# Offsets of a chunk convolved and cut two half steps earlier, their transfers ahead of the strips, the first ones issued by two engines

## The chip, the cores and the metric

The kernel runs on the 8 cores of one Trainium2 chip: two dies of four cores each. A core has a matrix engine (PE, with PEld for its weight loads), a vector engine (DVE), a scalar engine (ACT), GpSimd (POOL) and SyncE (SP), which here only issues transfers. The engines run side by side and meet through semaphores. The metric is the time of the slowest core in device microseconds; less is better. Each core does one image's half of the output channels (4 images, 2 halves of 64 channels); no core talks to another.

## The reference

```python
x = _L0_conv_ref(x, ...)   # only the last 32x32 patch changes: up to 4 rounds of attention, stopped by an F test
# the second layer, on x [4, 128, 128, 128]:
xd = relu(group_norm(conv1x1(x, w1), g1, b1))          # 32 channels
offset1 = conv3x3(xd, w_off)                           # 18 channels: dy and dx of 9 taps
# deform_conv(xd, offset1, w_def):
py = gy + ky + dy
px = gx + kx + dx
y0 = jnp.floor(py)
x0 = jnp.floor(px)
sampled = corner(y0, x0, wy0 * wx0) + corner(y0, x0 + 1, wy0 * wx1) + corner(y0 + 1, x0, wy1 * wx0) + corner(y0 + 1, x0 + 1, wy1 * wx1)
out1 = jnp.einsum('bckhw,ock->bohw', sampled, w.reshape(w.shape[0], C, K * K))
out = out1 + xd
out = relu(group_norm(conv1x1(out, w3), g3, b3)) + x
```

So after the first layer and the first group norm, every pixel of the 32 channels of `xd` needs 18 offsets from a 3x3 convolution, and each of the 9 taps takes a bilinear sample at its own offset.

## The kernel before, in words

`phase1` streams x, does the attention of the last patch and the first group norm (about the first 165 us of the profile). `phase2` does all of the deformable convolution (165 us to about 545 us), `phase3` is a fallback that runs only if some offset is larger than one pixel, and `phase4` does the last group norm and stores the result.

`phase2` walks down the image in 8 chunks of 16 rows (`CHUNKS`, called t or T here, 0 to 7). A chunk has 9 taps; `s` counts taps over the whole image (72), and k is the tap in its chunk. The program of PE and of ACT is a loop over `STEPS` = 48 half steps n, six to a chunk: a row of three taps (`u` = n // 2) is sampled in two half steps. One half step on PE is: `offsets(s)` for one or two later taps, `add_taps(n - 2)` (the nine-tap convolution of what was sampled two half steps ago, into `ps_sum`), whatever side work `uses(n)` names, and `sample(n)` (104 or 120 small matmuls of `planes` and `xT` into `ps_v`). All engines run their own program in order, so the order of these calls is the order of the work.

The path of the offsets of chunk T is this:

- `("conv", 0), T` among the side work: PE convolves `shifted` (rows of `xd`, loaded by `load_shifted(T)`) into the one bank `ps_side`; ACT's `drain` copies it to `x36`, which the trace shows as `x`.
- `cut(T, stage)` on POOL: four instructions split `x36` into three bf16 parts, `cuts`. They stand behind POOL's `positive(s)` (`hatp`) of two successive taps, and after the first of these DVE does `reach(T)`, a maximum over `x36` for the fallback.
- `place_cuts(T)`: eight transfers move the parts from `cuts` to the rows of `pxd` (4) and of `pyd` (4), all issued by SP. They wait for `cut_step`.
- `offsets(s)` on PE: spreads the x and y offset of tap s from `pxd` and `pyd` to `ps_d` and `ps_y`. For the first tap of a chunk it waits until all eight transfers have landed (`px_loaded`). PE runs `offsets` four to six taps ahead of the sampling; the first tap of chunk T comes in half step n = 6T - 3.
- From there ACT (`distance`, `fall`), DVE (`triangle`, `weigh`) and POOL (`positive`) make the weights `planes`, which `sample` reads.

The other work on SP's queue: `load_strips(T)` loads the rows of `xd` that chunk T samples into one of three sets of `xw`, and waits until the chunk that last used the set has been added up (`sums_ready`, by `add_up(T - 3)` behind tap 5 of chunk T - 2). Then come the loads of x for the end (`xres`). The side bank `ps_side` is also used by `("h", 0)` and `("h", 1)`, the last 1x1 convolution of a finished chunk.

Where the convolution of the offsets stands is set by these numbers:

```python
CONV_STEP = lambda t: 0 if t else 1      # conv of chunk t + 1 in half step 6t + this
CUT_AT = {5: (0, 1), 6: (2, 3)}          # stages of cut(t + 1) behind these taps of chunk t
CUT_LATER = lambda t: 0 if t else 1      # one tap later in chunk 0
REACH_AT = 5
```

Of the kernel before, what the change touches and what calls it, by code (L numbers as in the profile page):

```python
# [34 lines left out]
K = 3  # L35
TAPS = K * K
# [8 lines left out]
CHUNKS = H // ROWS  # L45
# [8 lines left out]
SPLIT = 3  # L54
# [5 lines left out]
WINDOW = 32  # L60
# [10 lines left out]
TURN = (0, 1, 0, 1)  # L71
HCHUNK = ROWS * W // 2
LAST_LOADS = 4
CONV_STEP = lambda t: 0 if t else 1
H_STEP = 2 * K + 2
CUT_AT = {5: (0, 1), 6: (2, 3)}
CUT_LATER = lambda t: 0 if t else 1
REACH_AT = 5
TURN_AT = 7
ADD_AT = TAPS + 5  # L80
TYPES = 4
# [649 lines left out]
def phase2(nc, patch, xdp, xst, gn, h_all, hstat, flag, xres, xres_ready, xown, first, last):  # L731
# [6 lines left out]
    with ExitStack() as ctx:  # L738
        sb = lambda n, s, d=F32: ctx.enter_context(nc.sbuf_tensor(n, s, d))
        sem = lambda n: ctx.enter_context(nc.semaphore(n))  # L740
        wbd, sel2, w36, pxd, pyd, shifted, xw = first
# [12 lines left out]
        cuts = sb("cuts", [C, SPLIT, BANK], BF16)  # L754
# [15 lines left out]
        LAST = CHUNKS - 1  # L770
# [10 lines left out]

        def uses(n):

            t, m = divmod(n, 2 * K)
            found = []
            if m == CONV_STEP(t) and t < LAST:
                found += [(("conv", 0), t + 1)]
            for b in range(2):
                if (n - H_STEP - b) % (2 * K) == 0 and n >= H_STEP + b:
                    found += [(("h", b), (n - H_STEP - b) // (2 * K))]  # L790
            return found
# [23 lines left out]
        with nc.Block() as block:  # L815

            @block.sync
            def _(sp):
# [19 lines left out]
                def place_cuts(t):  # L838

                    sp.wait_ge(cut_step, CUTS * (t + 1))  # L840
                    if t >= 2:
                        sp.wait_ge(y_filled, TAPS * (t - 1))
                    for to, first in ((pxd, 0), (pyd, TAPS)):
                        for q in range(4):
                            line = WINDOW * q
                            sp.dma_start(to[line:line + SPLIT * TAPS, t % 2, :],
                                         cuts[line + first:line + first + TAPS, :, :].rearrange("p n w -> p (n w)")).then_inc(px_loaded, 16)
# [6 lines left out]
                sp.wait_ge(xd_stored, 16 * QUARTERS)  # L854
                load_shifted(1)
                load_strips(1)
                load_strips(2)
                for t in range(LAST):
                    place_cuts(t + 1)
                    if t + 2 <= LAST:  # L860
                        load_shifted(t + 2)
                    if t + 3 <= LAST:
                        load_strips(t + 3)
                    for n in ((t, LAST) if t == 0 else (t,)):
                        for h in range(2):
                            sp.dma_start(xres[OWN * h:OWN * h + OWN, n * HCHUNK:(n + 1) * HCHUNK],
                                         xown[:, HCHUNK * (2 * n + h):HCHUNK * (2 * n + h + 1)]).then_inc(xown_loaded, 16)
# [8 lines left out]
            def _(pool):  # L876
# [35 lines left out]
                for s in range(SLOTS):  # L912
                    t, k = divmod(s, TAPS)
                    positive(s)
                    if t < LAST:
                        for stage in CUT_AT.get(k - CUT_LATER(t), ()):
                            cut(t + 1, stage)
                    elif k == 1:
                        last_done()
                        pool.wait_ge(far_max, 1)  # L920
                        in_turn(nc.gpsimd.partition_all_reduce(farall[:, :], farmax[:, :], W, bass.bass_isa.ReduceOp.max), far_all, 1)
# [3 lines left out]
            def _(act):  # L925
# [39 lines left out]
                    nc.scalar.activation(piece, piece, ACT.Relu, bias=gn[:, 1:2], scale=gn[:, 0:1]).then_inc(first_made, 1)  # L965
                for use in FIRST_USES:
                    drain(use)
                for s in range(AHEAD):
                    distance(s)
                    fall(s)  # L970
# [115 lines left out]
            def _(dve):  # L1086
# [60 lines left out]
                for s in range(SLOTS):  # L1147
# [3 lines left out]
                    if s + 1 < SLOTS:  # L1151
                        triangle(s + 1)
                    weigh(s, 0)
                    if t < LAST and k == REACH_AT + CUT_LATER(t):
                        reach(t + 1)
                    if t < LAST and k == TURN_AT:
                        turn(t + 1)
                    if k == ADD_AT - TAPS and t:
# [391 lines left out]
```

## Time and profile before

| | |
|---|---|
| time, median of 3 runs | 584.32 us (583.63 to 587.26) |
| the profiled execution's own time | 583.71 us |
| its span on the slowest core (6) | 581.9 us; other cores 572.3 to 579.2 us |
| PE busy | 410.5 us (71%) |
| DVE busy | 316.6 us (54%) |
| ACT busy | 210.7 us (36%) |
| POOL busy | 129.4 us (22%) |
| mean granted clock of PE, core 6 | 0.822 |

The span is from the first to the last instruction of core 6. Busy shares are averages over stages that have different limits, so the rows below are taken from the stage that the change touches. The granted clock is PE's, as a share of 2.4 GHz: 1.00 is the full level, 0.50 is 1.2 GHz.

### The profile page before, as it was taken

To read this page: it belongs to the slowest core of one execution; us is meant where nothing else is said; L and a number is where in the kernel's file an instruction comes from. 1 tells how busy PE (TensorE), PEld (TensorE's weight loads), DVE (VectorE), ACT (ScalarE), POOL (GpSimd) and SP (SyncE) were. 2 spreads that over 40 slices of the span, in tenths; PEclk is the share of its full clock that TensorE was granted. 3 is DMA by queue.
4 is the path that set the end of the run, shared out by engine and by line. 5 is a ranking of instruction groups with operands and counts; after the bars stand their busy time and mean duration, and the time that the engine had idled before them with its cause. 6 is when DMAs were issued, how large, how long until landed. Compare 5 with 4: busy or idle time off the path is not lost. (4 is left out here: it accounts for less than half of the span.)

```text
span 581.9 us, 19085 instructions; the slowest of 8 cores (572.3 to 581.9 us)
## 1 busy us (share of the span) xinstructions
PE 410.5 (71%) x8469; PEld 288.2 (50%) x8520; DVE 316.6 (54%) x584; ACT 210.7 (36%) x426; POOL 129.4 (22%) x132
## 2 busy tenths in 40 slices
PE   0749799977351786976986986985995997599400
PEld 0224344432210255755765775775774776478400
DVE  0227376754650963772791791791792784372171
ACT  1302222221131543542642652652652564352161
POOL 5200003000011341340350350350350351120000
PEclk9997778786565587996996996996996998989955
DMA  8996998973026503054033033034036002000048
GB/s 231 321 322 206 325 279 264 318 245 90 1 56 154 85 7 80 5 110 81 3 74 80 5 75 80 3 74 81 3 63 128 3 13 63 2 4 3 3 99 191
DMA packets 62039, 61.52 MB, mean 106 GB/s; under 512 B 34256, under 2 KB 49680, under 8 KB 61440
## 3 DMA queue, kind: packets, MB, share of 16 engines
q1 hardware_dynamic: 61056, 57.08, 38.3%
q0 software_dynamic: 464, 2.79, 1.4%
q8 instruction: 69, 1.13, 0.8%
q10 hardware_dynamic: 432, 0.37, 0.3%
q14 instruction: 18, 0.15, 0.1%
HBM read 51.33 MB, written 6.46 MB: 99 GB/s over the span
## 5 line engine op out<-in xcount | busy, mean ns | idle before, releaser
L1061 PE MATMUL ps_v<-planes,xT 32*32 32x252 f32 (+5 forms) x5376 | 128.4, 312 | 0.0
L893 POOL TENSOR_SCALAR hatp<-hat 128x512 f32<-128x512 f32 x72 | 74.9, 1040 | 230.8 <-DVE hat L1091 212.5
L1061 PEld LDWEIGHTS ps_v<-planes,xT 32*32 32x32 f32 x5376 | 99.4, 107 | 30.9 <-issue 9.3
L1091 DVE TENSOR_SCALAR hat<-away 128x512 f32<-128x512 f32 x72 | 36.8, 511 | 126.3 <-ACT away L941 126.3
L941 ACT ACTIVATE away<-ps_d 128x512 f32<-128x512 f32 x72 | 43.3, 602 | 143.0 <-remote 142.8
L1035 PEld LDWEIGHTS ps_sum<-vs,wbd 128*128 128x128 f32 x576 | 87.6, 212 | 8.3 <-issue 2.1
L1025 PE MATMUL ps_y<-pyd,sel 128*128 128x512 bf16 x72 | 30.9, 429 | 82.4 <-DMA pyd<-cuts 65.0
L1035 PE MATMUL ps_sum<-vs,wbd 128*128 128x140 f32 (+2 forms) x576 | 87.0, 307 | 0.0
L1107 DVE SCALAR_TENSOR_TENSOR planes<-ydown,hat 128x512 f32<-128x512 f32 x72 | 64.8, 901 | 0.8 <-ACT ady L947 0.6
L1101 DVE SCALAR_TENSOR_TENSOR planes<-ady,hat 128x512 f32<-128x512 f32 x72 | 57.6, 800 | 0.0
L1099 DVE SCALAR_TENSOR_TENSOR planes<-ydown,hatp 128x512 f32<-128x512 f32 x72 | 49.2, 683 | 11.5 <-POOL hatp L893 11.5
L405 PE MATMUL ps_y<-xr,w_in 128*32 128x480 f32 x256 | 44.4, 729 | 4.5 <-DMA xr<-in_x 1.6
L946 ACT ACTIVATE ydown<-ps_y 128x512 f32<-128x512 f32 x72 | 43.2, 601 | 10.0 <-DVE planes L1099 9.6
L953 ACT ACTIVATE vs<-ps_v 128x504 f32<-128x504 f32 (+1 forms) x96 | 42.8, 513 | 9.4 <-PE ps_v L1061 9.4
L947 ACT ACTIVATE ady<-ps_y 128x512 f32<-128x512 f32 x72 | 44.0, 611 | 0.0
L1023 PEld LDWEIGHTS ps_d<-pxd,sel 128*128 128x128 bf16 x72 | 7.0, 98 | 72.2 <-DMA pyd<-cuts 63.4
L529 DVE BATCH_NORM_STATS2 y2stat<-ps_y 128x6 f32<-128x480 f32 x32 | 21.1, 660 | 26.3 <-PE ps_y L405 26.2
L1014 PE MATMUL ps_side<-sums,w3r 128*64 128x112 f32 x256 | 30.5, 296 | 1.6 <-DVE sums L1125 0.9
L424 PE MATMUL ps_k<-patch,proj 128*32 128x512 f32 x32 | 18.7, 715 | 18.1 <-DMA others<-in_patches 18.1
L1014 PEld LDWEIGHTS ps_side<-sums,w3r 128*64 128x64 f32 x256 | 27.0, 158 | 3.6 <-issue 1.0
L1001 PE MATMUL ps_side<-shifted,w 96*32 96x448 f32 x192 | 23.5, 584 | 3.1 <-ACT shifted L961 3.1
L340 ACT ACTIVATE xres<-ps_y 128x256 f32<-128x256 f32 x16 | 6.2, 385 | 49.7 <-PE ps_y L414 49.7
(213 smaller groups left out, 451.6 us busy)
## 6 DMA issues: line engine op xcount, KB each, us to landing
xr<-in_x SPq DMA_DIRECT2D x16, 1920.0 KB, 12.5
shifted<-xd_padded SPq DMA_DIRECT2D x21, 320.0 KB, 4.7
xres<-in_xown SPq DMA_DIRECT2D x16, 256.0 KB, 4.2
out<-h_all SPq DMA_DIRECT2D x32, 128.0 KB, 2.4
xw<-xd_padded SPq DMA_DIRECT2D x28, 80.0 KB, 2.5
xd_padded<-xres SPq DMA_DIRECT2D x4, 520.0 KB, 7.2
others<-in_patches SPq DMA_DIRECT2D x1, 1536.0 KB, 16.3
h_all<-in_sel POOLq DMA_DIRECT2D x1, 1152.0 KB, 16.4
```

Source lines behind the costliest of these rows:

```text
L405: mm = nc.tensor.matmul(ps_y2[IMG[b], h, 0:UNIT], wf, xr[:, j, b, h * UNIT:(h + 1) * UNIT], start=True, stop=True)
L893: in_turn(nc.gpsimd.tensor_scalar(hatp[:, s % 2, :], hat[:, s % 2, :], -1.0, 1.0, ALU.mult, ALU.mult), hatp_ready, s + 1)
L941: nc.scalar.activation(away[:, s % 2, :], ps_d[:, :], ACT.Abs).then_inc(away_ready, 1)
L946: nc.scalar.activation(ydown[:, s % 2, :], ps_y[:, :], ACT.Copy)
L947: nc.scalar.activation(ady[:, s % 2, :], ps_y[:, :], ACT.Abs).then_inc(y_ready, 1)
L953: done = nc.scalar.activation(vs[:, V_AT[g]:V_AT[g + 1]], ps_v[:, g, 0:K * WIDTHS[g]], ACT.Copy)
L1014: nc.tensor.matmul(target[:, :, STRIDE * q:STRIDE * q + STRIDE], w3[:, q, :], sums[:, GROUP * b * STRIDE:GROUP * (b + 1) * STRIDE], start= ...
L1035: mm = nc.tensor.matmul(ps_sum[:, SUM_AT[g]:SUM_AT[g + 1]], wbd[:, TURN[g], K * ky + kx, :], vs[:, V_AT[g] + kx * WIDTHS[g]:V_AT[g] + (kx ...
L1061: mm = nc.tensor.matmul(out[IC * quad:IC * quad + IC], xT[part, t % 2, at + r * WINDOW:at + (r + 1) * WINDOW], moving, start=(r == i0 + ky ...
L1099: nc.vector.scalar_tensor_tensor(target, ydown[:, s % 2, :], 0.0, hatp[:, s % 2, :], ALU.max, ALU.mult).then_inc(planes_ready, 1)
L1101: nc.vector.scalar_tensor_tensor(target, ady[:, s % 2, :], -1.0, hat[:, s % 2, :], ALU.add, ALU.mult)
L1107: nc.vector.scalar_tensor_tensor(target, ydown[:, s % 2, :], 0.0, hat[:, s % 2, :], ALU.min, ALU.mult)
```

## The change

The convolution of the offsets of chunks 2 to 7 moves from half step 6(T - 1) to 6(T - 1) - 2, and the cuts and `reach` move with it by three taps, from behind taps 5 and 6 of chunk T - 1 to behind taps 2 and 3 (`SEEN`). Chunk 1 keeps its places. On SP, `load_strips(T)` is issued behind `place_cuts(T - 1)` and `load_shifted(T)`, in one pass of the loop, where it stood ahead of `place_cuts(T - 1)` before (and `load_strips(2)` ahead of the loop). Of the eight transfers of chunk 0, the four to `pyd` are issued by ACT ahead of its first `distance`, and no longer by SP. No instruction is added or taken away on PE, DVE or POOL.

```diff
--- before.py
+++ after.py
@@ -71,11 +71,10 @@
 TURN = (0, 1, 0, 1)
 HCHUNK = ROWS * W // 2
 LAST_LOADS = 4
-CONV_STEP = lambda t: 0 if t else 1
+CONV_STEP = lambda t: max(1, 2 * K * (t - 1) - 2)
 H_STEP = 2 * K + 2
-CUT_AT = {5: (0, 1), 6: (2, 3)}
-CUT_LATER = lambda t: 0 if t else 1
-REACH_AT = 5
+SEEN = lambda t: max(K + 3, TAPS * (t - 1) + 2)
+CUT_AT = ((0, (0, 1)), (1, (2, 3)))
 TURN_AT = 7
 ADD_AT = TAPS + 5
 TYPES = 4
@@ -781,10 +780,7 @@
 
         def uses(n):
 
-            t, m = divmod(n, 2 * K)
-            found = []
-            if m == CONV_STEP(t) and t < LAST:
-                found += [(("conv", 0), t + 1)]
+            found = [(("conv", 0), t) for t in range(1, CHUNKS) if n == CONV_STEP(t)]
             for b in range(2):
                 if (n - H_STEP - b) % (2 * K) == 0 and n >= H_STEP + b:
                     found += [(("h", b), (n - H_STEP - b) // (2 * K))]
@@ -840,7 +836,7 @@
                     sp.wait_ge(cut_step, CUTS * (t + 1))
                     if t >= 2:
                         sp.wait_ge(y_filled, TAPS * (t - 1))
-                    for to, first in ((pxd, 0), (pyd, TAPS)):
+                    for to, first in ((pxd, 0),) if t == 0 else ((pxd, 0), (pyd, TAPS)):
                         for q in range(4):
                             line = WINDOW * q
                             sp.dma_start(to[line:line + SPLIT * TAPS, t % 2, :],
@@ -854,13 +850,11 @@
                 sp.wait_ge(xd_stored, 16 * QUARTERS)
                 load_shifted(1)
                 load_strips(1)
-                load_strips(2)
                 for t in range(LAST):
                     place_cuts(t + 1)
                     if t + 2 <= LAST:
                         load_shifted(t + 2)
-                    if t + 3 <= LAST:
-                        load_strips(t + 3)
+                        load_strips(t + 2)
                     for n in ((t, LAST) if t == 0 else (t,)):
                         for h in range(2):
                             sp.dma_start(xres[OWN * h:OWN * h + OWN, n * HCHUNK:(n + 1) * HCHUNK],
@@ -912,10 +906,12 @@
                 for s in range(SLOTS):
                     t, k = divmod(s, TAPS)
                     positive(s)
-                    if t < LAST:
-                        for stage in CUT_AT.get(k - CUT_LATER(t), ()):
-                            cut(t + 1, stage)
-                    elif k == 1:
+                    for one, stages in CUT_AT:
+                        for n in range(1, CHUNKS):
+                            if s == SEEN(n) + one:
+                                for stage in stages:
+                                    cut(n, stage)
+                    if t == LAST and k == 1:
                         last_done()
                         pool.wait_ge(far_max, 1)
                         in_turn(nc.gpsimd.partition_all_reduce(farall[:, :], farmax[:, :], W, bass.bass_isa.ReduceOp.max), far_all, 1)
@@ -965,6 +961,11 @@
                     nc.scalar.activation(piece, piece, ACT.Relu, bias=gn[:, 1:2], scale=gn[:, 0:1]).then_inc(first_made, 1)
                 for use in FIRST_USES:
                     drain(use)
+                act.wait_ge(cut_step, CUTS)
+                for q in range(4):
+                    line = WINDOW * q
+                    act.dma_start(pyd[line:line + SPLIT * TAPS, 0, :],
+                                  cuts[line + TAPS:line + 2 * TAPS, :, :].rearrange("p n w -> p (n w)")).then_inc(px_loaded, 16)
                 for s in range(AHEAD):
                     distance(s)
                     fall(s)
@@ -1151,8 +1152,9 @@
                     if s + 1 < SLOTS:
                         triangle(s + 1)
                     weigh(s, 0)
-                    if t < LAST and k == REACH_AT + CUT_LATER(t):
-                        reach(t + 1)
+                    for n in range(1, CHUNKS):
+                        if s == SEEN(n):
+                            reach(n)
                     if t < LAST and k == TURN_AT:
                         turn(t + 1)
                     if k == ADD_AT - TAPS and t:
```

What PE's order says around the convolution for chunk 2; `ps_side<-shifted` is the convolution, `ps_sum<-vs` is `add_taps`, and `ps_d<-pxd` in row 553 is the first instruction that needs the placed offsets of chunk 2. Before:

```order
506 L1035 MATMUL ps_sum<-vs,wbd 128x168 x3
507 L1035 MATMUL ps_sum<-vs,wbd 128x140 x3
508 L1001 MATMUL ps_side<-shifted,w 32x448 x4
509 L1006 MATMUL ps_side<-shifted,w 32x64 x4
510 L1001 MATMUL ps_side<-shifted,w 32x448 x4
511 L1006 MATMUL ps_side<-shifted,w 32x64 x4
512 L1001 MATMUL ps_side<-shifted,w 32x448 x4
513 L1006 MATMUL ps_side<-shifted,w 32x64 x4
...
553 L1023 MATMUL ps_d<-pxd,sel 128x512
```

And in the changed kernel:

```order
478 L1036 MATMUL ps_sum<-vs,wbd 128x168 x3
479 L1036 MATMUL ps_sum<-vs,wbd 128x140 x3
480 L1002 MATMUL ps_side<-shifted,w 32x448 x4
481 L1007 MATMUL ps_side<-shifted,w 32x64 x4
482 L1002 MATMUL ps_side<-shifted,w 32x448 x4
483 L1007 MATMUL ps_side<-shifted,w 32x64 x4
484 L1002 MATMUL ps_side<-shifted,w 32x448 x4
485 L1007 MATMUL ps_side<-shifted,w 32x64 x4
...
553 L1024 MATMUL ps_d<-pxd,sel 128x512
```

The convolution stands 28 rows, two half steps, further ahead of row 553.

What SP has in its queue around the transfers of the cuts of chunk 3; `xw<-xd_padded` are the eight loads of `load_strips(4)`, which wait for `sums_ready2` at their head. Before:

```order
61 L824 DMA shifted<-xd_padded 32x20x128 x2
62 L835 DMA xw<-xd_padded 32x20x32 [waits sums_ready2]
63 L835 DMA xw<-xd_padded 32x8x32
64 L835 DMA xw<-xd_padded 32x20x32
65 L835 DMA xw<-xd_padded 32x8x32
66 L835 DMA xw<-xd_padded 32x20x32
67 L835 DMA xw<-xd_padded 32x8x32
68 L835 DMA xw<-xd_padded 32x20x32
69 L835 DMA xw<-xd_padded 32x8x32
70 L866 DMA xres<-in_xown 64x1024 x2
71 L846 DMA pxd<-cuts 27x1x512 [waits y_filled,cut_step]
72 L846 DMA pxd<-cuts 27x1x512 x3
```

In the changed kernel:

```order
61 L860 DMA xres<-in_xown 64x1024 x2
62 L842 DMA pxd<-cuts 27x1x512 [waits y_filled,cut_step]
63 L842 DMA pxd<-cuts 27x1x512 x3
64 L842 DMA pyd<-cuts 27x1x512 x4
65 L820 DMA shifted<-xd_padded 32x20x128 [waits side_filled]
66 L820 DMA shifted<-xd_padded 32x20x128 x2
67 L831 DMA xw<-xd_padded 32x20x32 [waits sums_ready2]
68 L831 DMA xw<-xd_padded 32x8x32
69 L831 DMA xw<-xd_padded 32x20x32
70 L831 DMA xw<-xd_padded 32x8x32
```

The transfers of the cuts of chunk 3 now come ahead of the loads of `load_strips(4)` and their wait, no longer behind them.

What ACT does at the start of `phase2`; `x<-ps_side` is the drain of the first convolution. Before:

```order
50 L965 ACTIVATE xw<-xw,gn 128x576
51 L965 ACTIVATE xw<-xw,gn 128x8x30
52 L933 ACTIVATE x<-ps_side 128x512
53 L941 ACTIVATE away<-ps_d 128x512
54 L946 ACTIVATE ydown<-ps_y 128x512
```

In the changed kernel:

```order
50 L961 ACTIVATE xw<-xw,gn 128x576
51 L961 ACTIVATE xw<-xw,gn 128x8x30
52 L929 ACTIVATE x<-ps_side 128x512
53 L967 DMA pyd<-cuts 27x1x512 x4
54 L937 ACTIVATE away<-ps_d 128x512
```

Four transfers have come between the drain and the first `distance`.

## Rows read from the trace of the kernel before

**Rows 1.** Longest waits of core 6: us in total, times, longest.

```profile
PE ps_y L1025 <- DMA pyd<-cuts: 65.0, 8, 15.1
```

**Rows 2.** Timeline of PE, its offset matmuls: start, us, [idle before <-releaser].

```profile
186.72 0.63 PE L1025 MATMUL ps_y<-pyd,sel 128*128 128x512 bf16 x1 [15.09 <-DMA pyd<-cuts]
...
223.51 0.63 PE L1025 MATMUL ps_y<-pyd,sel 128*128 128x512 bf16 x1 [7.50 <-DMA pyd<-cuts]
...
267.29 0.63 PE L1025 MATMUL ps_y<-pyd,sel 128*128 128x512 bf16 x1 [9.61 <-DMA pyd<-cuts]
275.02 0.38 PE L1025 MATMUL ps_y<-pyd,sel 128*128 128x512 bf16 x1 [0.16 <-issue]
...
398.67 0.63 PE L1025 MATMUL ps_y<-pyd,sel 128*128 128x512 bf16 x1 [7.41 <-DMA pyd<-cuts]
...
483.33 0.63 PE L1025 MATMUL ps_y<-pyd,sel 128*128 128x512 bf16 x1 [3.18 <-DMA pyd<-cuts]
490.62 0.38 PE L1025 MATMUL ps_y<-pyd,sel 128*128 128x512 bf16 x1 [0.16 <-issue]
```

**Rows 3.** Timeline of PE in chunk 4, between two of these waits.

```profile
362.86 0.38 PE L1025 MATMUL ps_y<-pyd,sel 128*128 128x512 bf16 x1 [0.16 <-issue]
...
365.17 2.76 PE L1061 MATMUL ps_v<-planes,xT 32*32 32x84 f32 x120
368.09 0.38 PE L1025 MATMUL ps_y<-pyd,sel 128*128 128x512 bf16 x1 [0.16 <-issue]
...
372.22 0.38 PE L1025 MATMUL ps_y<-pyd,sel 128*128 128x512 bf16 x1 [0.16 <-issue]
...
374.10 0.96 PE L1001 MATMUL ps_side<-shifted,w 96*32 96x448 f32 x8
...
380.29 0.38 PE L1025 MATMUL ps_y<-pyd,sel 128*128 128x512 bf16 x1 [0.16 <-issue]
...
386.30 1.04 PE L1014 MATMUL ps_side<-sums,w3r 128*64 128x112 f32 x10
...
387.96 0.39 PE L1023 MATMUL ps_d<-pxd,sel 128*128 128x512 bf16 x1
```

**Rows 4.** Timeline of POOL: the first and the last cut for the same wait.

```profile
379.65 0.94 POOL L902 CAST cuts<-x 128x512 bf16<-128x512 f32 x1
...
384.29 1.64 POOL L908 TENSOR_TENSOR cuts<-left,cuts 128x512 bf16<-128x512 f32 x1
```

**Rows 5.** Timeline of SP's queue: the strips, then the cuts of chunk 5.

```profile
384.33 4.53 SPq L835 DMA_DIRECT2D xw<-xd_padded  x8
...
390.20 3.34 SPq L846 DMA_DIRECT2D pxd<-cuts  x4
393.58 3.20 SPq L846 DMA_DIRECT2D pyd<-cuts  x4
```

**Rows 6.** Timeline of the start of phase 2, POOL and SP's queue.

```profile
175.16 1.15 POOL L908 TENSOR_TENSOR cuts<-left,cuts 128x512 bf16<-128x512 f32 x1
176.34 5.24 SPq L846 DMA_DIRECT2D pxd<-cuts  x4
181.62 3.20 SPq L846 DMA_DIRECT2D pyd<-cuts  x4
```

**Rows 7.** Timeline of DVE: a weight before the wait, and the first work behind it.

```profile
382.37 0.68 DVE L1099 SCALAR_TENSOR_TENSOR planes<-ydown,hatp 128x512 f32<-128x512 f32 x1
...
399.54 0.43 DVE L1091 TENSOR_SCALAR hat<-away 128x512 f32<-128x512 f32 x1 [7.13 <-ACT away L941]
```

**Rows 8.** Stretches: length, then PE, PEld, DVE, ACT, POOL busy, PE's clock, DMA.

```profile
354.30:398.70 44.40, 36.03 (x844) 29.92 (x851) 27.64 (x42) 20.25 (x42) 14.78 (x13) 0.88 0.26 52
231.00:236.00 5.00, 4.84 (x137) 3.91 (x137) 4.96 (x9) 3.45 (x9) 1.63 (x3) 1.00 0.02 3
351.00:356.00 5.00, 1.69 (x7) 1.72 (x9) 0.81 (x2) 1.44 (x3) 0.24 (x1) 0.50 0.57 129
85.00:90.00 5.00, 5.00 (x40) 2.00 (x32) 3.46 (x4) 3.44 (x5) 0.00 (x0) 0.81 1.00 299
```

## The prediction

> **What bounds the kernel now.** The page's busy shares name no engine: PE is busy 71% of the span and DVE 54%. The view to read next is the list of longest waits. Its largest entry of PE is one wait for the transfers from `cuts` to `pyd`, 65.0 us in 8 times, one for each chunk [rows 1]. PE's timeline shows where they stand: always at the first offset matmul of a chunk, 15.09 us ahead of chunk 0, 7.50 ahead of chunk 1, 9.61 ahead of chunk 2 and 7.41 ahead of chunk 5, but only 3.18 ahead of chunk 7 [rows 2]. The six of chunks 2 to 7 add up to 65.0 - 15.1 - 7.5 = 42.4 us.
>
> Is PE the engine that counts between those waits? Inside a chunk its instructions follow each other with 0.16 us of idle time at most [rows 3], and it is DVE that waits when PE stands still: it finishes what it has and idles 7.13 us until ACT gets the next offsets [rows 7]. Over a whole chunk of 44.40 us DVE works 27.64, ACT 20.25, POOL 14.78 and PE 36.03 [rows 8]. So a wait of PE here is time of the kernel, and it ends with a transfer.
>
> There is a second loss that the list of waits doesn't hold. After a wait PE's granted clock is 0.50, its lower level of 1.2 GHz, where it was 1.00 before [rows 8]; the offset matmul takes 0.63 us in place of 0.38 [rows 2]. I size it by one half step. The one that follows the wait has an offset, `add_taps`, the h work and 104 samples. The same without h takes 372.22 - 368.09 = 4.13 us at the full clock, and the h work 387.96 - 386.30 = 1.66, together 5.79 [rows 3]. After the waits of chunks 2 to 7 it took 7.73, 8.00, 8.55, 8.55, 8.41 and 7.29 us (the first is 275.02 - 267.29, the last 490.62 - 483.33 [rows 2]). The excess is 1.94, 2.21, 2.76, 2.76, 2.62 and 1.50, in sum 13.8 us.
>
> **The wait, taken apart.** Chunk 5 shows the chain. PE starts its convolution at 374.10 [rows 3]; the last cut ends at 384.29 + 1.64 = 385.93 [rows 4], 11.83 us later. SP begins to issue only at 390.20, since the eight strips and two loads of x stand ahead: 4.27 us in the queue [rows 5]. The eight issues last until 393.58 + 3.20 = 396.78, 6.58 us [rows 5], and PE goes on at 398.67 [rows 2], 1.89 us later. PE had arrived at 398.67 - 7.41 = 391.26. So PE gives the chain 391.26 - 374.10 = 17.16 us, the chain itself needs 11.83 + 6.58 + 1.89 = 20.30, and the queue adds 4.27: 3.14 + 4.27 = 7.41, the whole wait. Chunk 7, which has no strips ahead of it on SP, waits 3.18 [rows 2], which is the 3.14 alone. The two halves of the wait are thus known apart.
>
> **Part 1, two half steps more.** The convolution goes ahead by the two half steps between 362.86 and 372.22 [rows 3], 9.36 us of PE work that now lies between it and the need. The chain then has 17.16 + 9.36 = 26.52 us for its 20.30: 6.22 us to spare. PE's work is the same, in another order, so the move itself costs nothing on PE. `reach` and the cuts follow by three taps, which keeps them at the same distance from the convolution.
>
> **Part 2, the order on SP.** The strips of chunk T now stand behind the cuts of chunk T - 1, and a chunk ahead of the cuts of T. They still wait for `add_up(T - 3)` behind tap 5 of chunk T - 2, so they are issued at the same point as before and `turn` finds them in time. The cuts of T come behind tap 3 of chunk T - 1, seven taps later, when strips (4.53 us) and loads of x are long issued [rows 5]. That takes out the 4.27 us of queue. Either part alone would already do: with part 1 and the queue 1.95 us would be left to spare. With both, the six waits go: 42.4 us, and with them the 13.8 us at the lower clock, since PE no longer stands still at that point. `load_shifted(T)` still lies right behind the cuts of T - 1, a chunk minus two half steps ahead of its convolution. The tightest is chunk 2: shifted rows are issued behind the placed cuts of chunk 1, for which PE itself waits, and its convolution comes a whole half step after that wait ends. I count nothing for it, at worst one stall of a few us.
>
> **Part 3, the first transfers.** The cuts of chunk 0 are done at 176.31; SP issues `pxd` until 176.34 + 5.24 = 181.58 and `pyd` until 184.82 [rows 6], and PE idles all the while [rows 2]. With `pyd` on ACT, which has nothing else to do until PE's first offsets, four issues at SP's 0.80 us would end at 179.5, and SP's own at 181.58 set the end: 3.24 us less. If the two engines only took turns the gain would be 0, so 0 to 3.3; I take 3.2, because the other engine is idle and the 5.24 for `pxd` against 3.34 later points to the stores ahead in SP's own queue. Everything behind starts that much sooner. Chunk 1 keeps its convolution, its cuts and its wait of 7.50 us.
>
> **What is late next.** Without the wait a chunk lasts 391.26 - 362.86 + 5.79 = 34.2 us. DVE has 27.64 us of work in it, so it can follow. The tightest place is the sampling of the row of taps 0 to 2, since conv and cuts now stand at these taps. Tap weights of the tap whose offsets follow the convolution were complete at 382.37 + 0.68 = 383.05, 8.95 us after its start [rows 7]. In the new place PE asks for them after the rest of the half step (380.29 - 374.10 = 6.19), a full one (4.13) and the head of a third (365.17 - 362.86 = 2.31): after 12.63 us [rows 3]. That leaves 3.7 us. ACT and POOL have less to do than DVE. So PE stays the bound.
>
> **The sum.** 42.4 + 13.8 + 3.2 = 59.4 us. The profiled execution took 583.71 us, 0.6 below the median of 584.32, which changes nothing. 583.7 - 59.4 = 524.3 us.
>
> **The clock under a load without pauses.** Inside the chunks PE is busy 4.84 of 5.00 us at a granted clock of 1.00 [rows 8], for the 28 us between two waits. In phase 1, though, the clock is 0.81 in a stretch where PE is busy for all of its 5.00 us and the DMA engines move 299 GB/s [rows 8]. The change makes phase 2 one piece of over 200 us of PE work on all eight cores, which no row shows. The Trainium skill's "TensorE: Matmul & The Clock Gate", Part 1, says that a peak-current limit takes a whole die to 13/16 of the clock once a third core of it runs dense matmuls, and holds it there. The 0.81 of phase 1 agrees, the 1.00 of phase 2 with its small tiles does not. The sum goes by the 1.00; the other case is a rival.
>
> **Rivals.**
> - *The clock is limited.* If phase 2 gets 0.81 throughout once its pauses are gone, six chunks of 34.2 us take up to 1/0.81 times as long: 205 x 0.235 = 48 us more, 572. If it comes half way, 548. For it: the row at 0.81. Against it: all rows inside a chunk at 1.00. Chance 0.10.
> - *The change doesn't do what it says, and part of the waits stays.* If the chain stretches by more than 6.22 us, by slower issues or by transfers that land late next to shifted rows and strips, some wait is left. With 3 us each and 1.5 of lower clock, 4.5 x 6 = 27: 551 us. Against it: chunk 7's 3.18, which shows the chain without the queue. Chance 0.10.
> - *The lower clock isn't given back*, since other short stalls take the place of the wait: 524.3 + 13.8 = 538 us. Chance 0.05.
> - *Slower than before: the weights are late.* Reach and cuts now stand at taps 1 to 3 of the row that is sampled next. If DVE and POOL lose their lead there, PE must wait for the weights in each of six chunks. It decides at the 3.7 us above: beyond them the sample waits, and if the lead is gone altogether the 11.83 us from convolution to last cut lie on PE's path, with 2.76 at the lower clock: 14.6 x 6 = 88 us, 612. Chance 0.03.
>
> **How the numbers follow.** The forecast of 524.3 has 0.72. Its own bounds: 0 for part 3 gives 527.5, a stall at chunk 2 some 4 us more, 532. Downwards, another core than 6 may be slowest (all others had spans at least 2.7 us shorter), and chunk 1's wait may shrink: 517. The range of 517 to 556 holds the forecast, the partial wait, the clock not given back, and half of the limited clock, near 0.9. A measurement of this kernel tells a change from none at about 1%, 5.8 us. All cases but the last lie more than that below 584.3: faster 0.96, same 0.01, slower 0.03.
>
> **What the profile after would show.** Right: the wait `pyd<-cuts` on PE down from 8 times to 2, about 12 and 7.5 us, in sum near 20; chunks 34.2 us apart; SP's cuts issued at once behind POOL's last cut; ACT's four issues beside SP's; a clock of 1.00 from chunk 2 on; DVE's wait for ACT shorter. Wrong: waits of PE for `planes` at the first row of a chunk, a clock of 0.81 in phase 2, or a wait for shifted rows ahead of a convolution.

## The result, and the profile after

The changed kernel takes 525.02 us, median of 4 runs (522.91 to 528.04), beside 583.98 us (582.84 to 587.26) for the kernel before: a ratio of 0.899, 95% interval 0.893 to 0.905. The forecast was 524.3. The profiled execution took 522.91 us, its span on the slowest core (3) is 521.1 us, the other cores lie between 514.1 and 519.7. Medians and ranges below are of all executions; the ratios leave out single ones in which one die was disturbed, and the profile of experiment 3 is of such an execution.

The page's first part: busy us, share of the span, instructions.

```profile
PE 406.4 (78%) x8520; PEld 275.3 (53%) x8520; DVE 316.1 (61%) x584; ACT 211.0 (40%) x426; POOL 123.1 (24%) x132
```

PE does the same work (8520 weight loads, PEld, on both pages) in 521 us in place of 582. The list of waits of core 3 (us in total, times, longest) says where the difference lies:

```profile
DVE hat L1092 <- ACT away L937: 70.1, 32, 11.7
...
PE ps_d L1024 <- DMA pxd<-cuts: 11.8, 1, 11.8
...
PE ps_y L1026 <- ACT ady L943: 10.6, 6, 6.3
```

The 65.0 us in 8 times of [rows 1] are down to 11.8 for chunk 0 and one of 7.1 for chunk 1, which PE's timeline shows (start, us, [idle before <-releaser]), next to the first convolution and the head of a later chunk:

```profile
164.41 1.13 PE L1002 MATMUL ps_side<-shifted,w 96*32 96x448 f32 x8 [3.10 <-ACT shifted L957]
...
180.41 0.61 PE L1024 MATMUL ps_d<-pxd,sel 128*128 128x512 bf16 x1 [11.78 <-DMA pxd<-cuts]
...
217.11 0.61 PE L1024 MATMUL ps_d<-pxd,sel 128*128 128x512 bf16 x1 [7.06 <-DMA pyd<-cuts]
217.51 0.63 PE L1026 MATMUL ps_y<-pyd,sel 128*128 128x512 bf16 x1
217.94 2.78 PE L1036 MATMUL ps_sum<-vs,wbd 128*128 128x140 f32 x12
...
293.91 0.96 PE L1002 MATMUL ps_side<-shifted,w 96*32 96x448 f32 x8
...
309.68 1.49 PE L1036 MATMUL ps_sum<-vs,wbd 128*128 128x140 f32 x12
...
328.27 0.96 PE L1002 MATMUL ps_side<-shifted,w 96*32 96x448 f32 x8
...
390.66 1.01 PE L1036 MATMUL ps_sum<-vs,wbd 128*128 128x140 f32 x8 [0.50 <-issue]
...
482.31 1.01 PE L1015 MATMUL ps_side<-sums,w3r 128*64 128x112 f32 x10 [0.94 <-DVE sums L1126]
```

DVE's wait for ACT, 126.3 us in 38 times before, is 70.1 us in 32. From chunk 2 on no transfer is waited for. The chunks are 328.27 - 293.91 = 34.36 us apart, where the chunk of [rows 8] took 44.40. The `add_taps` behind the one wait that is left among samples, that of chunk 1, takes 2.78 us, and from there to 454 us 1.49 each time. The last row ends phase 2; it is the mark that I use below for all kernels: from the first convolution to it, 317.9 us.

Stretches of core 3 (length, then PE, PEld, DVE, ACT and POOL busy, PE's clock, DMA share, GB/s): the sampling ahead of the wait of chunk 1, that wait, the 4.4 us behind it, one chunk, and all of chunks 1 to 6 from then on.

```profile
199.00:209.00 10.00, 10.00 (x240) 6.65 (x240) 5.98 (x9) 5.39 (x12) 5.90 (x6) 0.81 0.01 4
209.50:217.10 7.60, 0.55 (x24) 0.30 (x8) 2.63 (x4) 0.00 (x0) 0.91 (x1) 0.69 0.13 33
217.10:221.50 4.40, 4.39 (x66) 3.81 (x73) 2.64 (x4) 2.47 (x5) 0.93 (x1) 0.57 1.15 230
256.90:291.10 34.20, 34.20 (x855) 27.09 (x845) 27.87 (x42) 20.29 (x42) 13.40 (x13) 1.00 0.35 71
224.00:434.00 210.00, 209.50 (x5192) 165.84 (x5197) 169.50 (x257) 124.91 (x260) 81.31 (x79) 1.00 0.32 66
```

PE is busy 209.50 of 210 us at the full clock. Ahead of the wait of chunk 1 the clock is 0.81; that is so in the kernel before too, and "The rivals" below comes back to it. DVE's 27.87 us in a chunk are the 27.64 of [rows 8]: it always had the room.

**Where the 59 us are.** The two slowest cores' spans differ by 581.9 - 521.1 = 60.8 us. Before, core 6 began its first convolution 2.9 us later (167.29 against 164.41), which differs from core to core and from run to run (159.1 to 167.3 us before). The stretch up to the mark was 375.5 us and is 317.9, 57.6 less, and what follows differs by 0.3. Over all 8 cores the medians of that stretch are 373.9 before and 318.3 after: 55.6 us. This median is the steadiest measure of phase 2, and the experiments are read by it as well as by their times; two further runs of the changed kernel gave 318.3 and 318.0. Each comes from one traced execution.

### The profile page after: what moved, and what is told of

The parts are those of the page before. It is cut to its first block and busy times, and to the rows that moved or that the text cites. A ratio compares the mean times of both kernels' runs of the same rounds, so it can differ in the third digit from the quotient of the medians.

```text
span 521.1 us, 19136 instructions; the slowest of 8 cores (514.1 to 521.1 us)
## 1 busy us (share of the span) xinstructions
PE 406.4 (78%) x8520; PEld 275.3 (53%) x8520; DVE 316.1 (61%) x584; ACT 211.0 (40%) x426; POOL 123.1 (24%) x132
## 3 DMA queue, kind: packets, MB, share of 16 engines
q0 software_dynamic: 464, 2.79, 1.5%
## 5 line engine op out<-in xcount | busy, mean ns | idle before, releaser
L887 POOL TENSOR_SCALAR hatp<-hat 128x512 f32<-128x512 f32 x72 | 66.6, 924 | 179.4 <-DVE hat L1092 165.1
L1092 DVE TENSOR_SCALAR hat<-away 128x512 f32<-128x512 f32 x72 | 42.0, 583 | 70.1 <-ACT away L937 70.1
L1036 PEld LDWEIGHTS ps_sum<-vs,wbd 128*128 128x128 f32 x576 | 79.4, 194 | 7.6 <-issue 1.0
L1036 PE MATMUL ps_sum<-vs,wbd 128*128 128x140 f32 (+2 forms) x576 | 79.5, 289 | 0.5 <-issue 0.5
L1102 DVE SCALAR_TENSOR_TENSOR planes<-ady,hat 128x512 f32<-128x512 f32 x72 | 54.3, 754 | 0.0
L1024 PE MATMUL ps_d<-pxd,sel 128*128 128x512 bf16 x72 | 29.5, 410 | 19.2 <-DMA pxd<-cuts 11.8
L1026 PE MATMUL ps_y<-pyd,sel 128*128 128x512 bf16 x72 | 29.3, 407 | 10.6 <-ACT ady L943 10.6
L1015 PE MATMUL ps_side<-sums,w3r 128*64 128x112 f32 x256 | 25.8, 265 | 1.6 <-DVE sums L1126 0.9
L1015 PEld LDWEIGHTS ps_side<-sums,w3r 128*64 128x64 f32 x256 | 22.4, 136 | 3.3 <-issue 1.0
```

The source lines that it names most:

```text
L887: in_turn(nc.gpsimd.tensor_scalar(hatp[:, s % 2, :], hat[:, s % 2, :], -1.0, 1.0, ALU.mult, ALU.mult), hatp_ready, s + 1)
L1015: nc.tensor.matmul(target[:, :, STRIDE * q:STRIDE * q + STRIDE], w3[:, q, :], sums[:, GROUP * b * STRIDE:GROUP * (b + 1) * STRIDE], start= ...
L1036: mm = nc.tensor.matmul(ps_sum[:, SUM_AT[g]:SUM_AT[g + 1]], wbd[:, TURN[g], K * ky + kx, :], vs[:, V_AT[g] + kx * WIDTHS[g]:V_AT[g] + (kx ...
L1102: nc.vector.scalar_tensor_tensor(target, ady[:, s % 2, :], -1.0, hat[:, s % 2, :], ALU.add, ALU.mult)
```

## The experiments

All runs have the kernel before on the same chip. "Phase 2" is the stretch just described, as the median of 8 cores.

**1. Part 1 alone: convolution, reach and cuts early, SP's order and the first transfers as before.**

```diff
                 load_strips(1)
+                load_strips(2)
...
-                        load_strips(t + 2)
+                    if t + 3 <= LAST:
+                        load_strips(t + 3)
```

The cut is against the changed kernel; ACT's four transfers are taken out as well, and SP issues all eight.

> Of the change only the first part: convolution, reach and cuts of chunks 2 to 7 two half steps earlier; SP's order and the first transfers as before. The prediction's text says that this part alone would do, with 1.95 us to spare: the six waits gone, about 583.7 - 42.4 - 13.8 = 527.5 us. Rival, found on reading the order again: on SP the strips of chunk T + 1 stand ahead of the cuts of T, and they wait for the sums behind tap 5 of chunk T - 1, while the cuts are now done behind tap 3. The queue then holds the cuts back to the same point of time as before, the waits stay near 7 us each, and the time stays within 1% of before, about 582 to 585 us.

577.23 us (573.96 to 578.57), ratio 0.987 (0.980 to 0.994); phase 2 364.9. The list of waits of core 2, and its chunk 4 on POOL (last cut), SP and PE:

```profile
PE ps_y L1023 <- DMA pyd<-cuts: 58.0, 7, 15.0
```

```profile
331.97 1.48 POOL L904 TENSOR_TENSOR cuts<-left,cuts 128x512 bf16<-128x512 f32 x1
...
340.13 5.01 SPq L831 DMA_DIRECT2D xw<-xd_padded  x8
345.19 1.19 SPq L862 DMA_DIRECT2D xres<-in_xown  x2
346.48 3.34 SPq L842 DMA_DIRECT2D pxd<-cuts  x4
349.86 3.20 SPq L842 DMA_DIRECT2D pyd<-cuts  x4
...
354.95 0.63 PE L1023 MATMUL ps_y<-pyd,sel 128*128 128x512 bf16 x1 [7.14 <-DMA pyd<-cuts]
```

The cuts are ready at 333.45, and SP issues them only at 346.48. Ahead of them stand strips that wait for the sums behind tap 5 and are issued at 340.13, however early the cuts are. In chunks 2 to 6 the time of the convolution was off the path; the queue set the end. Only the wait of chunk 7 is gone, which has no strips ahead of it: 7 times in place of 8. So the statement that either part alone would do is false for this one. The rival's number, 582 to 585 us, was missed too: of the 9.0 us, 3.1 are the wait of chunk 7, and the waits of chunks 2 to 6 are shorter by 4.6 in sum (37.9 before, 33.3 here, medians of 8 cores), which the rival had as unchanged; the cause of that is open.

**2. Part 2 alone: the order on SP.** The edit is that of the diff in the two places of `load_strips`, nothing else.

> Only the second part: on SP the strips behind the cuts of the chunk; convolution, cuts and first transfers as before. The chain taken apart says that each of the five waits of chunks 2 to 6 loses the queue and keeps 3.14 us, as chunk 7's does; with the lower clock at about 1.5 us each as behind chunk 7's wait: six waits of 3.2 in sum 19, six excesses of 1.5 in sum 9, so 583.7 - (42.4 - 19) - (13.8 - 9) = 555.5 us. The text of the prediction that either part alone would do would give 527.5.

561.45 us (558.31 to 562.95), ratio 0.962 (0.956 to 0.968); phase 2 346.0, so 27.9 less than before. Two waits of core 7:

```profile
301.85 0.39 PE L1021 MATMUL ps_d<-pxd,sel 128*128 128x512 bf16 x1 [2.79 <-DMA pyd<-cuts]
340.31 0.39 PE L1021 MATMUL ps_d<-pxd,sel 128*128 128x512 bf16 x1 [2.79 <-DMA pyd<-cuts]
```

The waits of chunks 3 to 7 are 2.79 to 2.83 us on this core, that of chunk 2 3.76; on all cores those of chunks 3 to 6 are 2.75 to 3.16. The chain had said 3.14 without the queue. It stands as it was taken apart: 4.27 us of queue fall away, and the 3 us that the convolution is too late stay. The lower clock does not stay each time: of the 32 half steps behind the waits of chunks 3 to 6 (8 cores), 22 take 5.8 to 6.0 us as without a pause, and ten 7.0 to 8.9. The time came out 5.9 us above the 555.5 that was expected, though phase 2 fell by 27.9 us against the 28.2 of that sum; the traced execution is the fastest of the four (558.31).

**3. Parts 1 and 2, the first transfers as before.** The edit takes ACT's four transfers out again.

> The whole change but for the first transfers, which SP issues all eight. If issuing on two engines is worth the 3.2 us of the sum: 3.2 us more than the changed kernel, about 528.2, and PE's wait ahead of chunk 0 at 15.1 in place of 11.8 us. Rival: it is worth nothing since both engines' issues slow each other: 525.0.

532.17 us (531.51 to 533.69), ratio 0.911 (0.905 to 0.917); phase 2 321.9. Together they take 52.0 us from phase 2, and alone 9.0 and 27.9. The 15.1 us that the pair has over the sum are those of a wait with two causes in a row: it ends with whichever is later, and only the pair removes both. The waits of chunk 2 and later are absent on all cores. The time was expected at 528.2; it is 4.9 to 7.2 us above the three medians of the changed kernel, which are not from the same runs, and phase 2 is 3.6 above. That 3.6 is not the same on all cores: six sample chunk 0 at a clock of 0.81, as in the row above, and have 321.8 to 322.3 us; the two that do it at 1.00 have 318.5 and 318.9, 0.2 and 0.6 more than the changed kernel's median.

**4. Part 3 alone: `pyd` of chunk 0 issued by ACT.**

```diff
+                act.wait_ge(cut_step, CUTS)
+                for q in range(4): ... act.dma_start(pyd[...], cuts[...])
```

> The kernel before with one thing of the change alone: ACT issues the four pyd transfers of chunk 0. Theory, two engines issue at once and phase 2 begins 3.3 to 3.6 us sooner, with everything behind as before: PE's first wait falls from 15.1 to about 11.8, the stretch from the first convolution to the end of phase 2 from 373.9 to about 370.4, the waits of chunks 1 to 7 stay, about 580.5. Rival, the three parts work only together, since the later waits give back what comes in sooner (a chain that hangs on SP's queue and not on PE): the wait of chunk 1 grows by what the first gave, phase 2 stays at 373.9, 584.

580.97 us (578.15 to 581.92, 10 runs), ratio 0.998 (0.995 to 1.002); phase 2 372.4, 1.5 less in place of 3.5. PE's first offset comes 16.2 us after its convolution in place of 19.4; in the three traces of the changed kernel it is 16.6, 16.3 and 16.1. The waits of chunks 1, 2, 3 and 4 end 3.6, 3.4, 3.0 and 3.2 us sooner after the first convolution (medians of 8 cores), those of chunks 5 to 7 1.7, 1.4 and 1.6 sooner, though the median wait of chunk 5 is 7.40 us as before (7.41). The rival, that chunk 1 gives it all back at once, is out; 1.7 us get lost halfway, and since the cores of this run differ by 7.3 us in phase 2 (368.6 to 375.9), whether by the edit or by scatter stays open. (Six of its cores sample chunk 0 at the full clock, and only two of the run of before.) In the full change, where the later waits are gone, the same edit is worth 321.9 - 318.3 = 3.6 us by the medians.

**5. PE kept busy in the pauses, kernel before otherwise.** 30 matmuls into `ps_d`, which is overwritten afterwards, stand ahead of the wait of chunks 2 to 6, and 12 ahead of that of chunk 7.

```diff
+FILL, FILL_LAST = 30, 12
...
+                    at_least(pe, away_ready, s)
+                    if k == 0 and t >= 2:
+                        for _ in range(FILL if t < LAST else FILL_LAST):
+                            nc.tensor.matmul(ps_d[:, :], sel2[:, 0, k, :], sel2[:, 1, 0:4, :].rearrange("p k m -> p (k m)"), start=True, stop=True)
                     pe.wait_ge(px_loaded, 16 * PLACED * (t + 1))
-                    at_least(pe, away_ready, s)
```

> The kernel before with 30 matmuls of 128x512 bf16 in the pause ahead of chunks 2 to 6 and 12 ahead of chunk 7, about 6.4 and 2.6 us of PE work into ps_d, whose result the next instruction overwrites. Nothing else is changed, so the waits for the transfers end when they did. If the lower clock comes from PE standing still, the half step behind the pause takes 5.8 us in place of 7.3 to 8.6: chunk 2, whose wait is 9.6 us, keeps part of its 1.9, the others give back 11.9, so 583.7 - 12 = 572 us. If the lower clock has another cause (the transfers that land at that time), nothing is given back: 583.7 us or somewhat more.

571.93 us (569.39 to 572.82), ratio 0.979 (0.971 to 0.987); phase 2 362.7, 11.2 less. Core 7 at the wait of chunk 6:

```profile
424.80 5.78 PE L1025 MATMUL ps_d<-sel 128*128 128x512 bf16 x26
431.44 0.39 PE L1027 MATMUL ps_d<-pxd,sel 128*128 128x512 bf16 x1 [0.86 <-DMA pyd<-cuts]
431.66 0.38 PE L1029 MATMUL ps_y<-pyd,sel 128*128 128x512 bf16 x1
431.88 1.49 PE L1039 MATMUL ps_sum<-vs,wbd 128*128 128x140 f32 x12
```

`add_taps` takes 1.49 us right behind the wait, though the transfers came no sooner: this wait ends 24.60 us after its convolution, and before 24.66 on the same core. Some matmul records are missing in the first row, so it counts 26. More work for PE, and 12 us less time: the second term of the sum, the lower clock behind a pause, is a cost of its own. It was put at 13.8 us, and the run gives back 11.2 to 12. Chunk 2's pause is too long to be filled: 2.4 us of it are left (median), and on seven cores the half step behind it still takes 7.6 us in place of 6.0.

**6. The changed kernel again**, as the base of the next two.

> The changed kernel once more, unaltered, beside the two versions below. Its profiled execution had phase 2 start at 160.3 us in the median of its cores where the kernels with other parts start at 164 to 165, though phase 1 is the same in all. If that is a matter of the single execution, phase 1 comes back to 164 or 165 us and phase 2 stays near 318 us, with a median time of 525 to 529. If the transfers on ACT's queue really shorten phase 1, the start stays near 160.

527.29 us (526.45 to 532.96), ratio 0.907 (0.898 to 0.916); phase 2 318.3. Its phase 2 begins at 163.4 us in the median of its cores, and at 165.6 in the third run: the 160.3 of the first was a matter of that execution.

**7. Chunk 1's convolution one half step earlier.**

```diff
-CONV_STEP = lambda t: max(1, 2 * K * (t - 1) - 2)
-SEEN = lambda t: max(K + 3, TAPS * (t - 1) + 2)
+CONV_STEP = lambda t: max(0, 2 * K * (t - 1) - 2)
+SEEN = lambda t: max(K + 2, TAPS * (t - 1) + 2)
```

> The changed kernel with the convolution of chunk 1 one half step earlier too (half step 0) and its cuts and reach behind taps 5 and 6 in place of 6 and 7. In the trace of the changed kernel the last cut of chunk 1 waits for the weights of tap 7; behind tap 6 it should end some 4.5 us sooner. If the chain theory holds for chunk 1 as for the others, its wait falls from 7.1 to about 2.6 us and the time by 4.5 to 5.5 us, to about 520. Rival: PE's convolution delays the first sampling in the stage where PE waits for ACT at each tap, and the gain is lost there: 525.

524.89 us (522.67 to 525.5), ratio 0.898 (0.893 to 0.904); phase 2 315.3, 3.0 less. The wait of chunk 1 falls on the slowest core from 7.0 to 4.60 us, and not to 2.6. It does end sooner by what was forecast, 48.0 us after the first convolution in place of 52.7 (medians of 8 cores). But PE also reaches it sooner, by 2.3 us (43.3 against 45.6); that its convolution now fills time in which it stood idle would explain this, and was not tested. Of the 4.7 us only 3.0 are left at the end of phase 2, and where the rest goes stays open.

**8. Chunk 1's `pyd` issued by ACT too, on top of 7.**

```diff
-                    for to, first in ((pxd, 0),) if t == 0 else ((pxd, 0), (pyd, TAPS)):
+                    for to, first in ((pxd, 0),) if t <= 1 else ((pxd, 0), (pyd, TAPS)):
...
+                        if s == TAPS:
+                            place_y(1)
```

> As the version before, and the four transfers of chunk 1 to pyd issued by ACT, ahead of its first distance of chunk 1, where it waits for PE anyway. The issues of SP last 3.2 us less, so the wait of chunk 1 should be gone (2.6 - 3.2), and with it its stretch at the lower clock, about 1.3 us: 7 to 9 us less than the changed kernel, about 517. Rival: as in chunk 0, two engines issuing at once take 1.3 us for each transfer in place of 0.8, and only half of it comes.

523.39 us, median of 4 runs (522.73 to 552.31), with too few for a ratio; phase 2 314.5, and the wait of chunk 1 still 3.86 on the slowest core. It ends 47.7 us after the first convolution, 0.2 sooner than in 7. Why so little came of 3.2 us of issues is read from its repetition (11 below).

**9. Cuts two taps later, convolution as in the change.**

```diff
-SEEN = lambda t: max(K + 3, TAPS * (t - 1) + 2)
+SEEN = lambda t: max(K + 3, TAPS * (t - 1) + 4)
```

> The changed kernel with reach and cuts of chunks 2 to 7 two taps later, behind taps 4 and 5 in place of 2 and 3; the convolution stays. This measures the 6.22 us of spare time: two taps of DVE at 2.6 us are 5.2, so about 1 us of it should be left and no wait of PE appear, time as the changed kernel, 525. If the spare time is smaller than the sum said, six waits of the missing part come back, and with waits of 1 to 3 us the time is 530 to 550.

536.53 us (534.14 to 537.16), ratio 0.919 (0.913 to 0.925); phase 2 328.1, 9.8 more than after. The waits of core 0, and PE at one chunk:

```profile
PE ps_d L1024 <- DMA pyd<-cuts: 20.0, 3, 11.7
...
PE ps_sum L1036 <- DVE sums L1126: 5.0, 6, 1.0
```

```profile
319.20 0.39 PE L1024 MATMUL ps_d<-pxd,sel 128*128 128x512 bf16 x1
319.42 0.38 PE L1026 MATMUL ps_y<-pyd,sel 128*128 128x512 bf16 x1
320.76 1.81 PE L1036 MATMUL ps_sum<-vs,wbd 128*128 128x168 f32 x12 [0.96 <-DVE sums L1126]
```

The spare time was there: of the six waits only that for chunk 7 came back, 1.29 us here and 0.8 to 1.3 on all cores. But both forecasts missed a new wait. DVE's `add_up` of the chunk before, which PE needs ahead of this `add_taps` since both use `ps_sum`, stands in DVE's order among the weights of the taps at which the cuts now are, and DVE's instructions last longer beside POOL's. Core 0 at that place, POOL and then DVE:

```profile
317.59 1.48 POOL L902 TENSOR_TENSOR cuts<-left,cuts 128x512 bf16<-128x512 f32 x1
```

```profile
317.97 1.38 DVE L1092 TENSOR_SCALAR hat<-away 128x512 f32<-128x512 f32 x1
319.27 0.68 DVE L1100 SCALAR_TENSOR_TENSOR planes<-ydown,hatp 128x512 f32<-128x512 f32 x1
319.87 0.61 DVE L1124 TENSOR_TENSOR sums<-ps_sum,xw 128x448 f32<-128x448 f32 x1
320.40 0.21 DVE L1126 TENSOR_TENSOR sums<-ps_sum,xw 128x64 f32<-128x64 f32 x1
...
321.74 0.42 DVE L1092 TENSOR_SCALAR hat<-away 128x512 f32<-128x512 f32 x1
```

The same `hat` takes 1.38 us beside the cut and 0.42 behind it. In the changed kernel it takes 1.32 and 1.30 beside the two cuts of that form as well; what is new is that `add_up` stands behind them. DVE has no idle time there, and PE waits 0.96 us for it in five chunks. On core 0 these waits are 5.0 us, that of chunk 7 is 1.3, and three pauses of PE with no releaser in the trace are 1.81, 0.57 and 0.70: 9.4 in all, of the 12.1 by which this core's 330.4 lies above 318.3. Over the medians of the cores the convolutions of chunks 3 to 6 stand 35.55 us apart in place of 34.35, so a chunk is 1.20 longer, of which 0.96 are this wait. So a share of 27.9 us in 34.4 does not mean that DVE has a lead at each tap.

**10 and 11. The changed kernel and the one of 8 in five rounds each on one chip.**

> The changed kernel unaltered, as the base for the one ahead of it: ratio 0.899 to 0.907 to the kernel before, as in its two runs so far.

> The kernel with chunk 1's convolution one half step sooner and its transfers issued by two engines, unaltered, in more rounds and beside the changed kernel on the same chip. In phase 2 it was 3.8 us shorter than the changed kernel, 0.7%. If that is its worth its ratio lies 0.007 below that of the changed kernel beside it; if the time between its phase 2 and the run of before was luck of the stretch ahead of phase 2, the two are within 0.003.

The changed kernel: 525.61 us (523.23 to 527.78), ratio 0.904 (0.899 to 0.909). The one of 8: 522.57 (521.2 to 526.35), ratio 0.901 (0.895 to 0.906). By the medians it is 3.0 us shorter, by the trace 4.0 in phase 2 (314.0 against 318.0), as in the first pair (3.8), and each of its 8 cores (308.6 to 315.0) is below each of the other's (317.7 to 318.9); but the intervals of the times overlap, so that it is faster than the change is likely, not shown. Core 3 of it at chunk 1, SP's queue, then ACT's and PE:

```profile
205.34 4.33 SPq L842 DMA_DIRECT2D pxd<-cuts  x4
209.71 1.81 SPq L820 DMA_DIRECT2D shifted<-xd_padded  x3
211.56 7.25 SPq L831 DMA_DIRECT2D xw<-xd_padded  x8
```

```profile
207.16 3.34 ACTq L968 DMA_DIRECT2D pyd<-cuts  x3
...
214.48 0.61 PE L1028 MATMUL ps_d<-pxd,sel 128*128 128x512 bf16 x1 [5.04 <-DMA pyd<-cuts]
```

POOL's last cut ends at 205.31, but ACT issues its first transfer only at 206.34, and its last three take 1.11 us each in place of 0.80. So the last issue of the cuts ends at 210.50, 5.2 us behind the cut and not the 3.3 of four issues at once. PE then goes on 3.98 us later, not 1.89 as in the chain. SP now issues the shifted rows at 209.71, ahead of the end of ACT's issues. The 16 cores of runs 8 and 11 bear out that this delays the last `pyd`: on three of them ACT's last issue ends 0.4 to 0.5 us behind the start of the shifted rows, and PE goes on 1.5 to 1.7 us later, as with SP alone in run 7 (1.5 to 1.9); on the other thirteen it ends 0.8 to 1.3 us behind, and PE goes on after 3.0 to 4.6. That order was not tried another way, so the cause is argued, not shown.

## Why the prediction was right, and where it was not

**The bound.** Right. Removing PE's waits for `pyd`, and with them the lower clock, gave the whole gain, and DVE follows with 27.87 us of work in 34.4.

**The waits of chunks 2 to 7, 42.4 us.** They are gone on every core. The term was that of core 6; the median of cores waited 41.0 us. It went by the slowest core's span, and a typical one had 1.4 us less to give.

**The lower clock, 13.8 us.** It was given back: `add_taps` takes 1.49 us after as in the middle of a chunk, and experiment 5 shows that PE standing still was its cause, and not the transfers that land at that time. For a typical core the term was too large: of the 55.6 us, 41.0 of waits and 3.6 of part 3 leave 11.0, and experiment 5 gave back 11.2 with chunk 2's share mostly unrecovered.

**Parts 1 and 2.** The chain held: 3.14 us without the queue became 2.75 to 3.16 in experiment 2 (chunks 3 to 6), and the 6.22 us to spare were enough for cuts two taps later, but for 1.29 us once (9). The step that failed is the sentence "Either part alone would already do". It took the queue for a constant 4.27 us behind the cuts. Experiment 1 shows the cuts 13.0 us in the queue (346.48 - 333.45), since the strips ahead of them wait for a sum behind tap 5: a place in the queue, not a length of time. For part 2 alone the text's own 3.14 already spoke against it. The sum wasn't touched, since it was made with both. With both, SP issues 0.03 us behind POOL's last cut, as said; core 3 at chunk 4, with 12.17 us from the convolution to the cut's end in place of 11.83:

```profile
304.60 1.48 POOL L902 TENSOR_TENSOR cuts<-left,cuts 128x512 bf16<-128x512 f32 x1
```

```profile
306.11 3.34 SPq L842 DMA_DIRECT2D pxd<-cuts  x4
```

**Part 3, 3.2 us.** 3.6 in phase 2 with the other two parts, 1.5 without them. The size was right for cores that sample chunk 0 at 0.81, the slowest ones among them, and not seen on those at 1.00 (3). The reason for it was not: I had put the slow issues down to the stores ahead in SP's own queue. After, in chunk 0, SP and ACT:

```profile
173.35 5.40 SPq L842 DMA_DIRECT2D pxd<-cuts  x4
```

```profile
173.35 5.14 ACTq L967 DMA_DIRECT2D pyd<-cuts  x4
```

ACT's queue, with no store ahead, takes 1.29 us for each as well. Both were slow at that time, whether from the stores or from each other is not shown, and the gain came all the same, since they end at 178.49 and 178.75.

**The chunk, 34.2 us.** 34.36 measured. The whole sum is 59.4 against 57.6 on the slowest cores: 6 x 0.16 = 1.0 us is the chunk, 0.5 the pause at 390.66, for which the trace names no releaser; 0.3 is left. That the median of the times fell within 0.7 us of the forecast is closer than the terms are: the start of phase 2 alone differs by some us from one execution to the next, and the changed kernel's three medians are 525.02, 527.29 and 525.61. So part of that closeness is luck.

**Weights in time.** Right: the tap that follows the convolution at 328.27 has its weights complete at

```profile
336.52 0.68 DVE L1100 SCALAR_TENSOR_TENSOR planes<-ydown,hatp 128x512 f32<-128x512 f32 x1
```

which is 8.93 us after it, where 8.95 was forecast, and PE does not wait for them. The neighbourhood is narrower than the text had it, though: with the cuts two taps further on, DVE did come late (9), for `add_up` and not for the weights.

**The rivals.** From 230 to 435 us the clock is 1.00 on all eight cores, with PE busy 94% or more in every 30 us: the load without pauses did not bring a lower clock about. But the prediction was wrong that phase 2 with its small tiles has only 1.00. The row of 199 us above has 0.81 with PE busy throughout and next to no transfers, and so has core 6 of the kernel before:

```profile
205.00:216.00 11.00, 10.80 (x271) 7.36 (x264) 6.98 (x11) 5.34 (x12) 6.47 (x7) 0.81 0.01 4
```

It ends with the pause ahead of chunk 1, and from 230 to 435 us no core of the changed kernel has it. Other cores sample the same chunk at 1.00. So a clock of 0.81 in phase 2, named as a sign of being wrong, is there, but in chunk 0 and unchanged by the edit. The Trainium skill's "TensorE: Matmul & The Clock Gate", Part 1, has the limit of 13/16 hold while the load of dense matmuls lasts; that level is seen here in phase 1 [rows 8] and in chunk 0, and not in the 200 us of load behind it. Why it doesn't come back there is not shown. No part of the waits of chunks 2 to 7 stayed, and no new pause took the clock back.

## What to carry to other kernels

When a wait ends with a transfer, take it apart into the time that the chain has, the time that it needs, and its place in the queue, and ask of each entry ahead in the queue what it waits for itself: moving the producer earlier is worth little behind an entry that hangs on something else. Two causes of one wait are to be removed together (52.0 us here, against 9.0 and 27.9 alone). Count the lower clock behind a pause as a term of its own: some 2 us for each pause of 6 to 10 us in this kernel, and often nothing behind one of 2.8.

## What the runs showed of the hardware

- Pauses of 2 to 4 us can cost the clock or not, and the fall can come behind them. In the kernel before chunk 7's 3.18 us were followed by the lower clock [rows 2]. In the run of part 2, a pause of 2.79 us left it at 1.00 and one of 2.83 did not; in experiment 5, 2.33 us left in chunk 2's pause on core 7 were followed by 1.90 us for `add_taps` and 1.85 on core 0 by 1.49. Core 1 of run 11 came out of 3.92 us at the full clock, and lost it in the sampling, which takes 2.34 us at the full clock and 3.50 here. So the half step behind a pause has to be read, not its first matmul. The first row is of part 2, the others of run 11:

```profile
379.14 0.61 PE L1021 MATMUL ps_d<-pxd,sel 128*128 128x512 bf16 x1 [2.83 <-DMA pyd<-cuts]
```

```profile
206.12 0.39 PE L1028 MATMUL ps_d<-pxd,sel 128*128 128x512 bf16 x1 [3.92 <-DMA pyd<-cuts]
...
206.56 1.94 PE L1040 MATMUL ps_sum<-vs,wbd 128*128 128x140 f32 x12
208.43 3.50 PE L1066 MATMUL ps_v<-planes,xT 32*32 32x84 f32 x104
```

- Eight issues of 27 rows each are not free: 0.80 us each, 6.5 us on the path of every chunk, and some 1.3 us each in the first transfers, right after the stores of `xd_padded`, on either queue. A second queue saves issues, but its transfers can land later: 3.0 to 4.6 us from the last issue to PE in place of 1.5 to 1.9, on thirteen of 16 cores (11).
- DVE's `TENSOR_SCALAR` over 128x512 takes 0.42 us alone and 1.30 to 1.38 beside POOL's `TENSOR_TENSOR` of the cuts (experiment 9 and the changed kernel), so that work of POOL is paid in part by DVE.
